# Index lookup by coded positions, and per-head row sums by one plane addition and one eight-row sum on a five-half ring

### What is the reference?

```python
def _pk(x, Wq_pk, pk_keys):
    b, n, _ = x.shape
    q = (x @ Wq_pk).reshape(b, n, P, HEADS, DIM_KEY).transpose(2, 0, 1, 3, 4)
    sim = jnp.einsum('pbnhd,pkhd->pbnhk', q, pk_keys)
    scores, idx = jax.lax.top_k(sim, PK_TOPK)
    idx0 = idx[0]
    idx1 = idx[1] * NUM_KEYS
    index = (idx0[..., :, None] + idx1[..., None, :]).reshape(b, n, HEADS, PK_TOPK * PK_TOPK)
    score = (scores[0][..., :, None] + scores[1][..., None, :]).reshape(b, n, HEADS, PK_TOPK * PK_TOPK)
    final_scores, pk_idx = jax.lax.top_k(score, FINAL_TOPK)
    final_indices = jnp.take_along_axis(index, pk_idx, axis=-1)
    final_scores = jax.nn.softmax(final_scores, axis=-1)
    return (final_scores, final_indices)
b, n, d = x.shape
q = (x @ Wq).reshape(b, n, HEADS, DIM) * DIM ** (-0.5)
kv_scores, indices = _pk(x, Wq_pk, pk_keys)
offsets = jnp.arange(HEADS, dtype=indices.dtype) * NUM_KV
ind = indices + offsets[None, None, :, None]
k = jnp.einsum('bnhk,bnhkd->bnhd', kv_scores, keys_table[ind])
v = jnp.einsum('bnhk,bnhkd->bnhd', kv_scores, values_table[ind])
# then causal attention over the 8 heads with q, k, v, and the product with Wo
```

### What was edited?

The index lookup compared each of 16 winning positions with 0..49 (`is_equal`), multiplied by the index and added up. It now adds position times 65,536 to every candidate index, subtracts the winning position times 65,536, and takes the minimum of the absolute values. The row sum made one half into a ninth plane, and added nine planes into the result when the other half was there. It now adds the two halves element by element and then sums eight planes, both after the second half has come. The ring has five halves instead of four, two buffers of candidates move into the room of `sim`, and the semaphores count ten groups instead of eight.

```diff
--- before.py
+++ after.py
@@ -36,6 +36,8 @@
     PAIRS.append((_off, _i0, _i1, _j))
     _off += (_i1 - _i0) * _j
 NPAIR = _off
+CODE = 65536.0
+HALVES = 5
 
 
 def constants():
@@ -61,7 +63,7 @@
         "c_upto": np.where(q <= k, 1.0, 0.0),
         "c_rank": np.broadcast_to(8.0 - np.arange(NE), (P, NE)),
         "c_headoff": np.broadcast_to(np.arange(PKH) * float(PKK * PKK), (P, PKH)),
-        "c_iota": np.broadcast_to(np.arange(NPAIR), (P, NPAIR)),
+        "c_place": np.broadcast_to(np.arange(NPAIR) * CODE, (P, NPAIR)),
         "c_ownhead": (np.arange(C)[None, None, :] // 8 == head_of_row),
         "c_valid": (tok < N_TOK),
         "c_headrow": (np.arange(P)[:, None] // TOPK == np.arange(PKH)[None, :]),
@@ -276,7 +278,7 @@
         sin = const("c_sin", [P, NT, 16])
         rank = const("c_rank", [P, NE])
         headoff = const("c_headoff", [P, PKH])
-        iota = const("c_iota", [P, NPAIR])
+        coded_place = const("c_place", [P, NPAIR])
         ownhead = const("c_ownhead", [P, 4, C])
         valid = const("c_valid", [P, NT])
         headrow = const("c_headrow", [P, PKH])
@@ -362,7 +364,7 @@
         m_skip = sb("m_skip", [P, C])
         gidx = sb("gidx", [P, 2, PKH, TOPK], U32)
         wnow = sb("wnow", [P, 2, PKH, TOPK])
-        rows = sb("rows", [P, 2, 17, P])
+        rows = sb("rows", [P, HALVES, 8, P])
         kv_tile = sb("kv_tile", [P, PKH, P])
         came = sb("came", [P, P])
         last_col, last_mix = sb("last_col", [P, 1]), sb("last_mix", [P, PKH])
@@ -371,7 +373,8 @@
         qt, sim = sb("qt", [P, 4, P]), sb("sim", [P, 16, PKK])
         sim2 = sb("sim2", [P, 16, PKK])
         best, bidx, bidf = sb("best", [P, 16, TOPK]), sb("bidx", [P, 16, TOPK], U32), sb("bidf", [P, 16, TOPK])
-        cand, cand2 = sb("cand", [P, PKH, NPAIR]), sb("cand2", [P, PKH, NPAIR])
+        spare = sim[:].rearrange("p g k -> p (g k)")
+        cand, cand2 = [spare[:, o:o + PKH * NPAIR].rearrange("p (h n) -> p h n", n=NPAIR) for o in (0, PKH * NPAIR)]
         cidx = sb("cidx", [P, PKH, NPAIR])
         fin, fposf = sb("fin", [P, PKH, TOPK]), sb("fposf", [P, PKH, TOPK])
         fpos = sb("fpos", [P, PKH, TOPK], U32)
@@ -1609,13 +1612,13 @@
              last_rows, last_in, last_out) = mid.signals(
                 "tile_in", "half_in", "sims", "s_shifted", "exps", "search_step", "found", "scaled", "summed",
                 "kv_stored", "stood", "last_ix", "last_rows", "last_in", "last_out")
-            landed = mid.signals(*[f"landed{s}" for s in range(8)])
+            landed = mid.signals(*[f"landed{s}" for s in range(2 * HALVES)])
             LAST = NT - 1
             steps = JOB + GROUPS + 6
 
             def row(n, k):
 
-                return rows[:, n // 4 % 2, n % 4 * 4 + k, :]
+                return rows[:, n // 2 % HALVES, n % 2 * 4 + k, :]
 
             def place(step):
 
@@ -1690,7 +1693,7 @@
                     n = step - JOB - 1
                     if 0 <= n < GROUPS:
                         t, h = n // 32, n // 4 % PKH
-                        act.wait_ge(*landed[n % 8](64 * (n // 8 + 1)))
+                        act.wait_ge(*landed[n % (2 * HALVES)](64 * (n // (2 * HALVES) + 1)))
                         for k in range(4):
                             ins = nc.scalar.activation(row(n, k), row(n, k), ACT.Copy,
                                                        scale=wnow[:, t % 2, h, n % 4 * 4 + k:n % 4 * 4 + k + 1])
@@ -1704,16 +1707,16 @@
                     t, h = n // 32, n // 4 % PKH
                     if n % 32 == 0:
                         q7.wait_ge(*found(t + 1))
-                    if n >= 8 and n % 2 == 0:
-                        q7.wait_ge(*summed(n // 2 - 3))
+                    if n >= 2 * HALVES and n % 2 == 0:
+                        q7.wait_ge(*summed(n // 2 - HALVES + 1))
                     for k in range(4):
                         nc.gpsimd.indirect_dma_start(
                             out=row(n, k), out_offset=None, in_=io["k_table"],
                             in_offset=bass.IndirectOffsetOnAxis(ap=gidx[:, t % 2, h, n % 4 * 4 + k:n % 4 * 4 + k + 1], axis=0),
-                        ).then_inc(*landed[n % 8].up(16))
+                        ).then_inc(*landed[n % (2 * HALVES)].up(16))
                     yield 5.4
-                for s in range(8):
-                    q7.wait_ge(*landed[s](64 * GROUPS // 8))
+                for s in range(2 * HALVES):
+                    q7.wait_ge(*landed[s](64 * len(range(s, GROUPS, 2 * HALVES))))
                 q7.wait_ge(*last_ix(1))
                 nc.gpsimd.indirect_dma_start(out=came[:], out_offset=None, in_=io["k_table"],
                                              in_offset=bass.IndirectOffsetOnAxis(ap=last_idx[:, 0:1], axis=0),
@@ -1779,14 +1782,14 @@
                     for h in range(PKH):
                         ins = nc.vector.max_index(fpos[:, h, 8:16], fin[:, h, 8:16], cand2[:, h, :])
                     step(ins)
-                    step(nc.vector.tensor_copy(flat(fposf), flat(fpos)))
+                    step(nc.vector.tensor_scalar(flat(fposf), flat(fpos), CODE, None, ALU.mult))
+                    step(nc.vector.tensor_tensor(cidx[:], cidx[:], bc(coded_place, [P, PKH, NPAIR], 1), ALU.add))
                     yield
-                    hot = sim2[:].rearrange("p g k -> p (g k)")[:, 0:TOPK * NPAIR].rearrange("p (k n) -> p k n", n=NPAIR)
+                    far = sim2[:].rearrange("p g k -> p (g k)")[:, 0:TOPK * NPAIR].rearrange("p (k n) -> p k n", n=NPAIR)
                     for h in range(PKH):
-                        step(nc.vector.tensor_tensor(hot, bc(fposf[:, h, :], [P, TOPK, NPAIR], 2),
-                                                     bc(iota, [P, TOPK, NPAIR], 1), ALU.is_equal))
-                        step(nc.vector.tensor_tensor(hot, hot, bc(cidx[:, h, :], [P, TOPK, NPAIR], 1), ALU.mult))
-                        step(nc.vector.tensor_reduce(gidf[:, h, :], hot, AX.X, ALU.add))
+                        step(nc.vector.tensor_tensor(far, bc(cidx[:, h, :], [P, TOPK, NPAIR], 1),
+                                                     bc(fposf[:, h, :], [P, TOPK, NPAIR], 2), ALU.subtract))
+                        step(nc.vector.tensor_reduce(gidf[:, h, :], far, AX.X, ALU.min, apply_absolute_value=True))
                         yield
                     dve.wait_ge(*exps(job + 1))
                     step(nc.vector.tensor_reduce(wsum[:, 0], wgt[:], AX.X, ALU.add))
@@ -1819,18 +1822,15 @@
                     n = at_step - JOB - 2
                     if 0 <= n < GROUPS and n % 2:
                         t, h, half = n // 32, n // 4 % PKH, n // 2
-                        dve.wait_ge(*scaled(n + 1))
-                        if half:
-                            dve.wait_ge(*summed(half))
                         if half % 2:
+                            one, other = rows[:, (half - 1) % HALVES], rows[:, half % HALVES]
+                            dve.wait_ge(*scaled(n + 1))
+                            nc.vector.tensor_tensor(other, one, other, ALU.add).then_inc(*summed.up())
                             if h == 0 and t:
                                 dve.wait_ge(*kv_stored(16 * t))
-                            nc.vector.tensor_reduce(kv_tile[:, h, :], rows[:, half // 2 % 2, 8:17].rearrange("p k c -> p c k"),
-                                                    AX.X, ALU.add).then_inc(*summed.up())
-                        else:
-                            nc.vector.tensor_reduce(rows[:, half // 2 % 2, 16, :],
-                                                    rows[:, half // 2 % 2, 0:8].rearrange("p k c -> p c k"),
-                                                    AX.X, ALU.add).then_inc(*summed.up())
+                            dve.wait_ge(*summed(half))
+                            nc.vector.tensor_reduce(kv_tile[:, h, :], other.rearrange("p k c -> p c k"), AX.X, ALU.add
+                                                    ).then_inc(*summed.up())
                     if at_step == JOB + GROUPS + 4:
                         dve.wait_ge(*kv_stored(16 * (NT - 1)))
                         for half in range(2):
```

### What does the profiler show before the change?

One profiled execution on the slowest core, in us unless ns is written; L12 is line 12 of the kernel. 1 busy time (PEld: TensorE's weight loads), 2 busy tenths in 40 slices (PEclk: granted clock), 3 DMA queues, 4 the chain that ended last, 5 costly groups with the idle time before them and its releaser, 6 DMA issues. The chain is left out here.

```text
span 14324.7 us, 127441 instructions
## 1 busy us (share of the span) xinstructions
PE 9013.3 (63%) x33792; PEld 5752.2 (40%) x33792; DVE 8973.5 (63%) x27112; ACT 5477.8 (38%) x12847; POOL 8160.7 (57%) x8204
## 2 busy tenths in 40 slices
PE   5754456676657666676667766676666766443376
PEld 3432223453435433454334433454334444332254
DVE  2266664667756676667856676666756677666623
ACT  1123332445434443444434443344424444333321
POOL 0037774677547673677636774577736776577700
PEclk6575556555765567555765557555675557555566
DMA  0012222222122212222122222122122221222210
GB/s 17 3 41 56 60 54 62 62 66 62 43 64 68 66 49 52 62 68 63 48 57 64 64 60 59 49 68 67 50 56 59 67 64 40 70 72 67 55 37 9
DMA packets 839532, 787.77 MB, mean 55 GB/s; under 512 B 627218, under 2 KB 672115, under 8 KB 838724
## 3 DMA queue, kind: packets, MB, share of 16 engines
q0 software_dynamic: 262400, 537.92, 14.3%
q1 hardware_dynamic: 576358, 241.20, 7.1%
HBM read 688.05 MB, written 90.49 MB: 54 GB/s over the span
## 5 line engine op out<-in xcount | busy, mean ns | idle before, releaser
L1710 POOL DMA_INDIRECT rows<-in_k_table,gidx x8192 | 8153.0, 995 | 5428.9 <-issue 2423.6
L1695 ACT ACTIVATE rows<-rows,wnow 128x128 f32<-128x128 f32 x8192 | 2575.5, 389 | 1569.3 <-DMA rows<-in_k_table,gidx 1555.1
L725 PE MATMUL psum<-kT,qT 64*128 64x512 f32 (+11 forms) x2880 | 1649.4, 835 | 743.9 <-DVE part_max L827 664.7
L827 DVE CUSTOM_DVE_ANT_0 probs<-psum,strip 128x512 f32<-128x512 f32 (+5 forms) x1440 | 755.1, 543 | 1704.1 <-PE psum L725 1696.0
L738 PE MATMUL psum<-sb_c_ident,probs 128*128 128x128 f32 (+2 forms) x4320 | 1072.0, 381 | 626.6 <-ACT turned_probs L797 395.5
L797 ACT COPY turned_probs<-psum 128x512 f32<-128x512 f32 (+3 forms) x1152 | 545.3, 473 | 2066.5 <-PE psum L738 2064.8
L1828 DVE TENSOR_REDUCE kv_tile<-rows 128x128 f32<-128x1152 f32 x512 | 1080.9, 2111 | 313.3 <-ACT rows L1695 173.0
L738 PEld LDWEIGHTS psum<-sb_c_ident,probs 128*128 128x128 f32 (+2 forms) x4320 | 685.9, 208 | 1428.9 <-issue 999.0
L1831 DVE TENSOR_REDUCE rows<-rows 128x128 f32<-128x1024 f32 x512 | 969.2, 1893 | 273.0 <-ACT rows L1695 147.3
L752 PE MATMUL psum<-v_h,turned_probs 128*128 128x65 f32 x4608 | 977.2, 375 | 126.7 <-DVE y_h L857 125.5
L752 PEld LDWEIGHTS psum<-v_h,turned_probs 128*128 128x128 f32 x4608 | 961.1, 301 | 153.3 <-issue 127.4
(11 more groups left out here) (447 smaller groups left out, 14519.7 us busy)
## 6 DMA issues: line engine op xcount, KB each, us to landing
rows<-in_k_table,gidx POOLq DMA_INDIRECT x8192, 2.5
dram_kv<-kv_tile SPq DMA_DIRECT2D x64, 512.0 KB
q_h<-dram_q SPq DMA_DIRECT2D x128, 256.0 KB
k_h<-dram_kv SPq DMA_DIRECT2D x128, 256.0 KB
dram_qpk<-qpkT SPq DMA_DIRECT2D x32, 576.0 KB
qt<-dram_qpk SPq DMA_DIRECT2D x72, 256.0 KB
dram_y<-y_h SPq DMA_DIRECT2D x64, 288.0 KB
y_all<-dram_y SPq DMA_DIRECT2D x8, 2304.0 KB, 11.0
```

Of the source, the lines that this page charges most:

```text
L725: nc.tensor.matmul(psum[0:rows, r:r + b - a], qT[part, tile(t)], kT[part, a:b], start=True, stop=True).then_inc(*scored.up())
L827: nc.vector.tensor_tensor_reduce(hb.probs[p % 2][0:rows, a:b], psum[0:rows, r:r + b - a], mask, 1.0, LOWEST, ALU.add, ALU.max, accum_out=h ...
L1695: ins = nc.scalar.activation(row(n, k), row(n, k), ACT.Copy, scale=wnow[:, t % 2, h, n % 4 * 4 + k:n % 4 * 4 + k + 1])
L1710: nc.gpsimd.indirect_dma_start(out=row(n, k), out_offset=None, in_=io["k_table"], in_offset=bass.IndirectOffsetOnAxis(ap=gidx[:, t % 2, h, ...
```

### What were the times without the change?

| What | Value |
|---|---|
| Time, median of 3 runs | 14341.17 us (14337.82 to 14344.85) |
| Time of the profiled execution | 14326.5 us |
| Span of the profiled execution | 14324.7 us |
| Busy: TensorE, VectorE, GpSimd, ScalarE | 9013.3, 8973.5, 8160.7, 5477.8 us |
| One pass with all three lanes, six in a row | 1650 us |
| Front alone; front and middle; middle and back; back alone | 860, 1452, 1416, 695 us |
| Issues of gathered rows, x8192 | 8153.0 us, 995 ns each |
| In the pass from 5612 us: last gather issued; next pass's first copy | 7183.79 us; 7261.00 us |

### What was expected?

The in-order chain of VectorE and TensorE was taken to bound the six three-lane passes. 430 us there plus 16 us in two other passes, about 450 us saved, gave 13,890 us, range 13,600 to 14,100.

### What happened to the run time?

Run time went down by 2.6%.

The changed kernel takes 13,968.84 us (median of 3 runs, 13,951.56 to 13,969.60), 372.3 us less than the 14,341.17 us of before: a ratio of 0.9736 (95% interval 0.9714 to 0.9759). The forecast was 13,890 us in a range of 13,600 to 14,100 us.

What follows compares the result with a forecast made beforehand.

Steps and rivals of the forecast that it cites:

- the three-lane passes are bound by the chain of VectorE and TensorE and not by GpSimd: Six three-lane passes: VectorE, busy 1118.62 of 1650 us, otherwise waits for TensorE; GpSimd waits 72.8 + 62.3 us for the ring.
- GpSimd issues its gathers at a fixed pace: Three-lane passes: GpSimd's gathers come at a fixed pace, apart from waits for VectorE to free a half of the ring.
- 60% of the freed VectorE time shows: Three-lane passes: of some 120 us less VectorE work, 72 us a pass shows, 430 us in six.
- the passes with one other lane gain 8 us each: Two passes where GpSimd sets the pace: only the first search gets shorter, some 8 us each.
- 60% of 54 us: Row sums in three-lane passes: 0.85 us less VectorE per head, 64 times, 54 us, of which 60% was taken to show.
- the fifth half gives little, as GpSimd ends early: Ring: a fifth half only removes waits of GpSimd, whose last gather is issued 77 us before the pass ends.
- The strongest way to the other side, doubled ring waits and 14,500 us: Even halves freed late double GpSimd's 135 us waits a pass, freed VectorE time is lost: about 14,500 us; slower: chance 0.03.
- the first and last pass don't change: First and last pass: no change in time from the edit.
- the passes were to give 446: Sum over passes: 430 us from six three-lane passes plus 16 us from two with one other lane, about 450 us.

### Why was the prediction right, and where it was off?

The main cause: the coded lookup takes a 0.986 us operation of VectorE per head out of a chain of VectorE and TensorE that sets the pace of the six three-lane passes. Alone in the kernel before, it brings 312 us of 372 (14,330.78 to 14,018.47 us), and put on as the last part 285 (14,253.71 to 13,968.84 us). New sums and fifth half together bring 77 us alone and some 50 us on top of the lookup; this last number is small beside the spread of the lookup's four runs, 57 us.

- **That the three-lane passes are bound by the chain of VectorE and TensorE and not by GpSimd: right in the main.** Taking 65 us of VectorE out of such a pass shortened it by 49 us with the lookup alone, and putting 66 us back into the changed kernel lengthened it by 50 us. But GpSimd has a part in it, as 40 us less in its gather instructions made the pass 13 us shorter. TensorE's part was not tested: it rests on VectorE's waits for attention scores, 200.2 us before and 222.0 after.
- **That GpSimd issues its gathers at a fixed pace: wrong.** In a three-lane pass its gather instructions took 1063.8 us instead of 1019.8.
- **That 60% of the freed VectorE time shows: right as an average, wrong as a common rate.** All together, 119 us less VectorE per three-lane pass gave 66 us, 56%. But the lookup's 65 us gave 49 (75%), and the 54 us of the sums, with the fifth half, gave 17.5 (1601.5 to 1584.0 us), a third. The 60% was taken from VectorE's busy share of 68%, which says nothing of how much freed time shows, so that it came out near 56% is luck.
- **That the passes with one other lane gain 8 us each: wrong, as a term was missing.** The mechanism named was there: with the lookup alone they got shorter by 7 and 8.5 us. But in the changed kernel they got longer, by 24.4 and 1.0 us. The missing term is the hold of GpSimd: a gather instruction of GpSimd that begins while VectorE adds two operands that both lie in SBUF lasts up to 1.98 us instead of 0.94. In the pass of front and middle lane GpSimd sets the pace, and its gather instructions went from 1034 to 1064 us. With the addition replaced by a sum of equal length that reads one operand (the first half's rows left out), they took 1034 us and the pass 1446.0 instead of 1476.4 us. In the three-lane passes that exchange gave 13 us each, and in the whole about 105 us. Of the sums 60% of 54 us was expected in each of six passes, 194 us, and some 50 us came; the hold is the largest part of what is missing.
- **That the fifth half gives little, as GpSimd ends early: true with the old sums, false with the new ones.** With the old sums, five halves and four give the same time (14,025.76 and 14,018.47 us). With the new ones four halves cost about 155 us (14,123.29 us), 26 us per three-lane pass, and GpSimd waits 67.7 us for the ring instead of 29.2. The new sums free an even half only with the odd one after it, and the fifth half makes up for that. The reason given was wrong as well: the time after GpSimd's last gather is no slack that takes up its waits. It was 69 us in the changed kernel and 63 us with four halves, and the pass got 26 us longer all the same. In the changed kernel the lane's last sum begins 35 us after the last gather (7051.14 against 7016.36 us), and its last copy at 7076.18 us, 9 us before the pass ends. With four halves the new sums are 105 us slower than the old ones.
- **The strongest way to the other side, doubled ring waits and 14,500 us: didn't come.** Waits for the ring fell from 135 to 29 us per pass. With four halves they were 68 us, and with the old lookup and five halves 82.9 us. The case that this forecast is nearest to, new sums with four halves and the old lookup, was not run.
- **That the first and last pass don't change: right for the first (860.2 and 860.5 us), missed by 15 us for the last.** There the same 2,117 matrix instructions took 514.6 us instead of 494.3, at a mean granted clock of 0.60 instead of 0.62. All the kernels with a part of the change show 706 to 719 us in it against 694.9, whichever part it was, by one profile of each.

The forecast was 79 us too low. By the profiled executions 357.6 us came where the passes were to give 446, and the missing 88 us are these: 32 in the six passes with three lanes, which gave 66 us each and not 72, 32 in the pass of front and middle lane, 9 in that of middle and back lane, and 15 in the last.

The Trainium skill, page "SBUF — State Buffer", section "Who interferes with whom", states that a VectorE instruction with two SBUF inputs contends with a GpSimd instruction that reads SBUF, and that a `tensor_reduce` on this chip never does. By that rule, the trace agrees: 1063.98 against 1034.45 us of gather instructions with the addition exchanged for a `tensor_reduce` of equal length. The same section infers that a `tensor_tensor` doesn't delay the writing of a DMA's descriptors by GpSimd. Here the instruction that issues a gather is held; it reads its indices from SBUF, and no run separates that reading from the writing of descriptors.

### What carries over to other kernels?

When several lanes share in-order engines, price a change per pass and per pacing engine: with the lookup alone, VectorE time paid 75% where VectorE's chain set the pace (49 of 65 us), and little where GpSimd did (7 of 66 us). Before replacing a reduction by an elementwise addition of two SBUF tensors, look for gathers issued by GpSimd beside it: an operation that is shorter on VectorE can lengthen the passes that GpSimd paces, here by 24 us. And when a buffer is freed later than before, the ring may have to grow with it: here that was worth 155 us, and the same length with the old sums nothing.

### What did the runs show of the hardware that was not expected?

How long a gather instruction is held can be read from the timeline of a three-lane pass of the changed kernel (start us, duration us, engine, line; only the lines of GpSimd and VectorE):

```profile
6010.18 0.94 POOL L1713 DMA_INDIRECT rows<-in_k_table,gidx  x1 [0.30 <-issue]
6011.32 1.23 DVE L1828 TENSOR_TENSOR rows<-rows 128x1024 f32<-128x1024 f32 x1 [4.99 <-ACT rows L1698]
6011.43 1.94 POOL L1713 DMA_INDIRECT rows<-in_k_table,gidx  x1 [0.30 <-issue]
6012.66 1.87 DVE L1832 TENSOR_REDUCE kv_tile<-rows 128x128 f32<-128x1024 f32 x1
6013.67 0.94 POOL L1713 DMA_INDIRECT rows<-in_k_table,gidx  x1 [0.30 <-issue]
```

The addition runs from 6011.32 to 6012.55 us. The gather instruction that starts 0.11 us into it ends at 6013.37, 0.82 us after the addition, and is 1.0 us longer than its neighbours. The next one, begun while the 1.87 us reduction still runs, takes the usual 0.94 us. This holds wherever in the addition it begins: in the pass of front and middle lane 63 gather instructions begin inside one of the 64 additions, and 58 of them end 0.81 to 0.83 us after it; the other five begin in its last 0.12 us. It looks as if a gather instruction did its first 0.13 us, waited until the addition is over, and then did the other 0.8 us, but that is read into the times and not shown. It doesn't fit all of them: in the whole execution seven begin in the first 0.03 us of an addition, and they take 0.94 us. With the addition replaced by a sum over five planes, which reads one operand, there is no such wait. The timeline of that kernel shows it in the pass of front and middle lane, where 63 gather instructions begin inside one of these sums and none lasts longer than 0.96 us:

```profile
1971.36 1.25 DVE L1828 TENSOR_REDUCE rows<-rows 128x128 f32<-128x640 f32 x1
1971.45 0.95 POOL L1713 DMA_INDIRECT rows<-in_k_table,gidx  x1 [0.31 <-issue]
1972.65 1.88 DVE L1833 TENSOR_REDUCE kv_tile<-rows 128x128 f32<-128x1024 f32 x1
1972.70 0.95 POOL L1713 DMA_INDIRECT rows<-in_k_table,gidx  x1 [0.30 <-DVE rows L1828]
```

In the pass of front and middle lane of the changed kernel 147 of the 1,025 gather instructions are longer than 1.05 us, by 95 us in all. The additions stand beside 40 of them (30 us), the lookup's subtractions beside 59 (41 us) and the scan of the state-space layer beside 26 (18 us). The kernel before had this too, with 113 such instructions and 66 us, of which 59 stand beside its two lookup operations (36 us) and 29 beside the scan (21 us).

What stays open is why the last pass shows a lower granted clock in the profiles of all kernels with a part of the change.
